# Two attention loops of a decoder: the row of maxima made by GpSimd and TensorE and copied by ScalarE

### What does this kernel compute?

```python
scores = jnp.einsum('bnqh,bnkh->bnqk', q, k) / scale        # scale = sqrt(16)
scores = jnp.where(causal, scores, ...)                     # first loop only
attn = jax.nn.softmax(scores, axis=-1)                      # exp(s - max over k) / sum
ctx = jnp.einsum('bnqk,bnkh->bnqh', attn, v)
```

### Which lines change?

VectorE no longer makes the two parts of the maxima nor copies the turned rows. GpSimd makes the parts (without the sign), the matmul turns them with minus the identity (the bfloat16 identity is loaded with scale -1), and ScalarE copies the result to `mrow` after the exponentials of key tile 1 (causal loop) or 9 (cross loop). In the causal loop the turn stands after unit 7 instead of 3. The ring of banks waits for a semaphore of ScalarE at the places of the turned rows. ScalarE's first copy, `row(0)`, stands behind the splitting of the late keys or queries. GpSimd's reloads of values stand between its parts.

```diff
...
                 for dst, src in env.loads["c"]:
...
-                act.activation(env.cb[:, :], env.cf[:, 0:P], ACT.Copy)
+                act.activation(env.cb[:, :], env.cf[:, 0:P], ACT.Copy, scale=-1.0)
...
                 def read(c, s):
...
     LEAD = U if causal else 5
...
-    BEHIND = 3 if causal else 4
-    rest_after = {(1, BEHIND + 1 + 2 * i): n for i, n in enumerate(keys.rest)} if causal else {}
+    BEHIND = 7 if causal else 4
+    ROW_AT = 1 if causal else 9
+    rest_after = {(1, 4 + 2 * i): n for i, n in enumerate(keys.rest)} if causal else {}
...
     project_at = {3 + 2 * (KD * i + k): (n, k) for i, n in enumerate(LATER) for k in range(KD)}
     split_after = {10 + 4 * i: n for i, n in enumerate(LATER)}
...
     def shift_at(g):
...
         return at(g + 1, BEHIND) + 1 if g < GROUPS - 1 else at(g, U - 1) + 1
+    shift_places = {shift_at(g): g for g in range(GROUPS)}
+    def reduced(place):
+        return place + 1 - sum(at_ <= place for at_ in shift_places)
...
     VLOADS = 1 if NK % P == 0 else 2
...
         s_mq = [sem(f"{name}_mq{u}") for u in range(R)]
...
+        s_step = sem(name + "_step")
         if not causal:
-            s_cuts = sem(name + "_cuts")
-        s_step = sem(name + "_step")
+            s_mx = sem(name + "_mx")
+        s_mrow = sem(name + "_mrow")
...
             def _(sp):
                 def maxima(g, u):
-                    sp.wait_ge(s_1free, shift_at(g) + 1)
+                    sp.wait_ge(s_mrow, g + 1)
                     for odd in range(2):
...
+                by = lambda g: mx[:, g % 2, :].rearrange("p (o c) -> p o c", o=2)
+                def parts(g):
+                    if causal:
+                        pool.wait_ge(s_1free, reduced(at(g, U - 1)))
+                    else:
+                        pool.wait_ge(s_mx, g + 1)
+                    if g:
+                        pool.wait_ge(s_1, shift_at(g - 1) + 1)
+                    pool.tensor_copy(mh[:, :, 0, :], by(g)).then_inc(s_step, 1)
+                    pool.wait_ge(s_step, g + 1)
+                    pool.tensor_tensor(mh[:, :, 1, :], by(g), mh[:, :, 0, :], ALU.subtract).then_inc(s_mh, 1)
                 if not causal:
                     for n in LATER:
                         queries.split.pool_lo(pool, n)
...
                 for g in range(R):
...
                 if not causal:
-                    for g in range(GROUPS - R):
-                        reload_v(g, g % R)
+                    for g in range(GROUPS):
+                        if 2 <= g <= GROUPS - R + 1:
+                            reload_v(g - 2, (g - 2) % R)
+                        parts(g)
                     return
+                parts(0)
                 for n in keys.rest:
                     keys.split.pool_lo(pool, n)
...
                 for g in range(GROUPS):
+                    if g + 1 < GROUPS:
+                        parts(g + 1)
                     for kt in range(KT):
...
                         if kt == 1 and 1 <= g <= GROUPS - R:
...
                 def bank_free(place):
...
                     if place >= R1:
-                        pe.wait_ge(s_1free, place - R1 + 1)
+                        if place - R1 in shift_places:
+                            pe.wait_ge(s_mrow, shift_places[place - R1] + 1)
+                        else:
+                            pe.wait_ge(s_1free, reduced(place - R1))
...
                 def unit(g, u, n, first):
...
-                    pe.matmul(M_PS(g), mh[:, :, :, :].rearrange("p o e c -> p (o e c)"), env.identb,
+                    pe.matmul(M_PS(g), mh[:, :, :, :].rearrange("p o e c -> p (o e c)"), env.minus_identb,
...
                 def scores(g, u, kt, h, first):
...
                         if kt == 0 and before:
                             output(g - 1)
+                        if kt == ROW_AT and g + 1 < GROUPS:
+                            row(g + 1)
+                def row(g):
+                    act.wait_ge(s_1, shift_at(g) + 1)
+                    act.activation(mrow[:, :], M_PS(g), ACT.Copy).then_inc(s_mrow, 1)
...
                     for n in keys.rest:
                         keys.split.act_mid(act, n)
+                    row(0)
...
                 else:
...
                         if n > LATER[0]:
                             queries.split.act_mid(act, n - 1)
                     queries.split.act_mid(act, LATER[-1])
+                    row(0)
...
                 for g in range(1, GROUPS):
...
+                    if causal and g >= 2 and n == 0:
+                        dve.wait_ge(s_mh, g - 1)
...
                     if qt is None:
...
                     else:
...
-                by = lambda g: mx[:, g % 2, :].rearrange("p (o c) -> p o c", o=2)
                 def of_cuts(g):
-                    dve.wait_ge(s_1free, at(g, U - 1) + 1)
-                    dve.tensor_reduce(mx[:, g % 2, :], part[:, g % 2, :, :], AX, ALU.max).then_inc(s_cuts, 1)
-                def high(g):
-                    if causal:
-                        dve.wait_ge(s_1free, at(g, U - 1) + 1)
-                    else:
-                        dve.wait_ge(s_cuts, g + 1)
-                    dve.tensor_scalar(mh[:, :, 0, :], by(g), -1.0, None, ALU.mult).then_inc(s_step, 1)
-                def low(g):
-                    dve.wait_ge(s_step, g + 1)
-                    dve.scalar_tensor_tensor(mh[:, :, 1, :], by(g), -1.0, mh[:, :, 0, :], ALU.mult, ALU.subtract).then_inc(s_mh, 1)
-                def shift(g):
-                    dve.wait_ge(s_1, shift_at(g) + 1)
-                    dve.tensor_copy(mrow[:, :], M_PS(g)).then_inc(s_1free, 1)
+                    dve.wait_ge(s_1free, reduced(at(g, U - 1)))
+                    if g >= 2:
+                        dve.wait_ge(s_mh, g - 1)
+                    dve.tensor_reduce(mx[:, g % 2, :], part[:, g % 2, :, :], AX, ALU.max).then_inc(s_mx, 1)
...
                 for g in range(GROUPS):
                     for n in range(U):
...
                         if g and n == 0 and not causal:
...
-                        if g and n == BEHIND - 3:
-                            high(g - 1)
-                        if g and n == BEHIND - 2:
-                            low(g - 1)
-                        if g and n == BEHIND:
-                            shift(g - 1)
                 if not causal:
...
-                high(GROUPS - 1)
-                low(GROUPS - 1)
-                shift(GROUPS - 1)
...
 def heads_tail(nc, env, name, OT, wo, bo, bv, hb=None):
...
-        env.identb = env.cb[:, :]
+        env.minus_identb = env.cb[:, :]
...
```

### Where does the old version spend its time?

How to read it: one execution, slowest core, us unless ns; L and a number is a source line. 1 busy time by engine, 2 the same in 40 slices (tenths; PEclk the granted TensorE clock), 3 DMA queues, 4 the chain that set the end, 5 groups by cost and what they waited for, 6 DMA issues and landing times. The chain is left out here.

```text
span 1573.0 us, 24784 instructions
## 1 busy us (share of the span) xinstructions
PE 1409.2 (90%) x9358; PEld 761.8 (48%) x9358; DVE 1085.0 (69%) x2384; ACT 741.9 (47%) x995; POOL 332.4 (21%) x393
## 2 busy tenths in 40 slices
PE   6886699989999979758998889999999999999976
PEld 3554478865988876423334412333333333332555
DVE  3988645563212218767884789999999999993447
ACT  2443244421111101325664315777777777778431
POOL 2332120024000026742334420000000000000241
PEclk9998699999999989958999869999999999999998
DMA  9644430016989842674430650332223322220001
GB/s 345 224 147 146 142 86 1 1 47 229 303 278 301 279 132 62 189 208 122 122 89 25 187 167 7 92 91 64 64 66 94 94 63 64 64 63 2 1 1 53
DMA packets 148745, 185.56 MB, mean 118 GB/s; under 512 B 15724, under 2 KB 124800, under 8 KB 148499
## 3 DMA queue, kind: packets, MB, share of 16 engines
q1 hardware_dynamic: 136908, 152.22, 32.4%
q0 software_dynamic: 9200, 29.64, 6.2%
q10 hardware_dynamic: 2518, 2.13, 0.4%
HBM read 129.52 MB, written 54.15 MB: 117 GB/s over the span
## 5 line engine op out<-in xcount | busy, mean ns | idle before, releaser
L1938 DVE TENSOR_REDUCE xa_part<-psum 128x1 f32<-128x512 f32 x768 | 481.2, 682 | 26.0 <-PE psum L1798 24.7
L1897 ACT ACTIVATE xa_P<-psum 128x1024 f32<-128x1024 f32 (+1 forms) x416 | 403.3, 1021 | 138.9 <-PE psum L1822 137.7
L1822 PE MATMUL psum<-sa_Q,xa_K 50*128 50x512 bf16 (+3 forms) x1664 | 262.9, 380 | 4.6 <-DMA sa_Q<-xa_mrow 3.6
L1798 PE MATMUL psum<-xa_K,sa_Q 48*128 48x512 bf16 x768 | 240.9, 397 | 6.0 <-DVE xa_part L1938 4.5
L1838 PE MATMUL psum<-xa_P,xa_V 128*32 128x512 f32 (+1 forms) x1664 | 222.5, 607 | 0.4 <-ACT xa_P L1897 0.4
L1798 PEld LDWEIGHTS psum<-xa_K,sa_Q 48*128 48x128 bf16 x768 | 59.1, 93 | 234.5 <-DVE xa_part L1938 203.4
L1935 DVE CUSTOM_DVE_ANT_0 psum<-psum,cf_sb 128x128 f32<-128x128 f32 (+3 forms) x256 | 119.3, 515 | 32.7 <-PE psum L1798 32.5
L1822 PEld LDWEIGHTS psum<-sa_Q,xa_K 50*128 50x128 bf16 (+3 forms) x1664 | 102.3, 96 | 77.1 <-ACT xa_P L1897 21.1
L1191 PEld LDWEIGHTS psum<-xtT,wgu 128*128 128x128 f32 x992 | 115.5, 192 | 5.8 <-issue 4.6
L1191 PE MATMUL psum<-xtT,wgu 128*128 128x128 f32 x992 | 115.9, 275 | 1.4 <-issue 0.8
L1738 POOL DMA_DIRECT2D xa_V<-vx x16 | 16.7, 1042 | 435.6 <-PE psum L1838 431.1
(11 more groups left out here) (237 smaller groups left out, 2125.9 us busy)
## 6 DMA issues: line engine op xcount, KB each, us to landing
wgu<-in_f_gu SPq DMA_DIRECT2D x31, 1024.0 KB
xa_K<-kx SPq DMA_DIRECT2D x192, 100.1 KB, 5.1
wdn<-in_f_dn SPq DMA_DIRECT2D x31, 512.0 KB
vx<-xv_v SPq DMA_DIRECT2D x48, 256.0 KB, 3.8
xa_V<-vx POOLq DMA_DIRECT2D x16, 768.0 KB, 6.4
sa_Q<-qs SPq DMA_DIRECT2D x64, 96.0 KB, 2.3
sa_K<-ks SPq DMA_DIRECT2D x64, 96.0 KB, 2.3
sa_Q<-qx SPq DMA_DIRECT2D x64, 96.0 KB, 2.3
```

The source lines that it names most:

```text
L1798: last = pe.matmul(out[:, 0:width], hb.q(u)[tile:tile + HALF, to, qt * P:(qt + 1) * P], hb.k(u)[tile:tile + HALF, to, e * BANK:e * BANK + ...
L1822: last = pe.matmul(out(j), hb.k(u)[tile:tile + depth, to, kt * P:kt * P + r], hb.q(u)[tile:tile + depth, to, q0(kt):L], start=(half == 0), ...
L1897: act.activation(Pr[0:r, (u * KT + kt) % PR, h:h + 2, 0:w_], S_PS(p)[0:r, :, 0:w_], ACT.Exp, scale=SCALE).then_inc(s_exp, 1)
L1938: dve.tensor_reduce(part[:, g % 2, col + qt, e:e + 1], src, AX, ALU.max).then_inc(s_1free, 1)
```

### How long did it take before?

| What | Value |
|---|---|
| Time, median of 3 runs (lowest to highest) | 1564.86 us (1563.59 to 1571.62) |
| The profiled execution (its own time is not listed apart from the three above): its span | 1573.0 us |
| Busy over the span: PE, DVE, ACT, POOL | 90%, 69%, 47%, 21% |
| Cross loop, 980 to 1380 us (400 us): PE, DVE, ACT, POOL busy | 394.30, 386.65, 312.60, 19.75 us |
| Cross loop: one group, one ordinary key tile | 32.8 us, 2.49 us |
| Causal loop: one group in its steady part | 8.69 us |
| Causal loop, 740 to 780 us (40 us): PE, DVE, ACT, POOL busy | 36.95, 35.11, 25.13, 15.61 us |
| Granted TensorE clock in both stretches | 1.00 |

### Did it help?

The edit cost 0.58% of the run time.

The changed kernel took 1577.03 us (median of 8 runs, 1572.99 to 1581.97) against 1566.05 us before (8 runs, 1561.71 to 1571.62): ratio 1.0058, 95% interval 1.0035 to 1.0081, some 9 us slower. A second set gave 1578.41 (10 runs) against 1566.45 us (13 runs), ratio 1.0081 (1.0047 to 1.0116). Five of the ten runs of the changed kernel in that set took 1567 to 1573 us and five 1584 to 1586 us; the trace taken there is of one of 1570.77 us, so no trace shows where the slower five spent the difference. The prediction was 1557 us (1550 to 1565).

What follows compares the result with a forecast made beforehand. The prediction took TensorE and VectorE as both nearly full in the cross loop, TensorE nearly as full as VectorE in the causal; 7.5 + 3.5 - 3 = 8 us saved gave 1557 us, range 1550 to 1565 us.

Steps and rivals of the forecast that it cites:

- half a microsecond's net gain: Causal loop: 3.5 us saved in 14 groups, set against 3 us lost at the loop's start.
- 3.5 us saved in the causal loop: Causal loop: VectorE sheds copy and two parts, 0.36 us a group; 0.25 us counted for 14 groups, 3.5 us.
- 3 us lost at the start: Causal loop's start: maxima's DMA waits for ScalarE's copy, SyncE's queue comes free later, delaying values, first exponentials, loads: 3 us.
- 7.5 us saved in the cross loop: Cross loop: earlier parts on GpSimd end TensorE's wait; 6.8 us over 15 groups plus 0.7 us at the first.
- The wait for the parts: Cross loop, once a group: transposing matmul's 0.46 us wait for VectorE's second part should go, GpSimd starting about 1.3 us earlier.
- 0.7 us at the first group: Cross loop's first group: the copy no longer stands behind a reduction, 0.7 us saved.
- 0.45 us a group: Cross loop: 0.45 us of the 0.64 us excess between exponentials comes back in each of 15 groups, 6.8 us.
- The way to the other side: Both loops: TensorE's work limits gains to 1 us; delayed stores and ScalarE's causal copy cost 8 us: 1572 us; slower 0.10.

### Why was the prediction wrong?

Below, "the mark" is ScalarE's last rounding of a whole block of keys ahead of the causal loop; times counted from it compare the same stage of different traces, and a loop ends with its last output copy. Eight traces were taken: two of the kernel before, two of the changed one, and four of kernels between them.

**The main cause.** The causal loop, where I expected half a microsecond's net gain, costs 8 to 12 us: its turning matmul now stands at a place where VectorE and ScalarE wait for TensorE, and the first row of maxima is copied 4 us late, which holds TensorE idle and is followed by two groups at granted clock 0.50. With the change in the cross loop alone the kernel's ratio to before is 0.9965, with both loops 1.0058 and 1.0081. And the loss comes with one line: on the kernel before, moving the turning matmul of the causal loop (and VectorE's copy behind it) from unit 3 to unit 7, nothing else, gives 1.0065 (1.0029 to 1.01), the same steady group of 8.92 us and the same slow start (VectorE's copy then stands behind its own work on the late keys; in the changed kernel ScalarE's stands behind both of its splits of them). Against a run of the kernel before in which the clock rose early, the changed causal loop ends 11.5 us later (171.7 - 160.2): 2.6 us until the first exponential, 1.8 us more in the first group, 4.4 us in the second (13.11 against 8.69), and 12 x 0.23 = 2.8 us in the others. Against the other trace of the kernel before, whose clock fell back, it is 7.8 us (171.7 - 163.9). The cross loop gives 2.9 us back. That leaves 5 to 9 us; the times say 9 to 11 us in one set (by the ratio and by the medians) and 12 to 13 in the other, and what goes beyond 9 us these traces do not explain.

**"3.5 us saved in the causal loop": wrong in sign.** The step was that VectorE's 0.36 us a group would come back in part, as VectorE is nearly full. It comes back not at all: with parts and copy on GpSimd and ScalarE and the matmul after unit 3, the group takes 8.70 us, before 8.69. VectorE waits for TensorE at two units of each group, first at unit 7 (the eighth bank of scores), which TensorE does after eight matmuls with values. From the reduction of unit 0 to that of unit 7 VectorE takes 3.89 us with parts and copy and 3.89 us without; arriving earlier, it waits 0.60 instead of 0.49 us ahead of unit 7, and the rest in small gaps. The waits of 0.49 us stood in the trace of before and I did not count them. And I did not price the new place of the matmul at all: after unit 3 TensorE has time there, since it waits for VectorE; after unit 7 VectorE and ScalarE wait for TensorE, and the matmul of 0.23 us pushes the next scores out: the exponentials of key tiles 1 and 2 start 2.52 us apart instead of 2.19, and the group grows by 0.23 us. That term, 2.8 us over 12 groups, stood in the sum at nothing.

**"3 us lost at the start": first step right, a second one missing.** The first copy, behind ScalarE's last split of the keys, did hold up SyncE's queue: the store behind the maxima's DMA left 2.7 us later, and the first exponential came 2.6 us later (23.8 us after the mark instead of 21.2). What I left out is TensorE's clock after the longer idle stretch that follows. In all eight traces TensorE is at granted clock 0.50 (1.2 GHz) before it falls idle there, and resumes at 0.50. After 3.4 to 5.9 us idle it was granted 1.00 (2.4 GHz) 3.5 to 4.9 us later (five traces). After 6.80, 7.47 and 7.53 us idle it worked at 0.50 for 26 to 29 us, through the first two groups, though busy in every microsecond. With the first copy of ScalarE moved ahead of the second split and nothing else, it came 2.0 us earlier, the first exponential too, the second group fell from 13.1 to 8.92 us, the loop ended 8 to 9 us earlier and the kernel's ratio to before went from 1.0058 to 0.9999. So 2 us of delay cost 8 to 9 us. The Trainium skill (TensorE: Matmul & The Clock Gate, Part 1) says that the clock has these two levels and that the number of slow matmuls differs between runs of the same kernel; the traces agree: the rows show 0.50 and 1.00, and the kernel before took 11.13 us for its second group in one trace and 8.69 in another. That the idle time decides between the early and the late rise is what eight traces suggest, and it is not shown: it was not varied by itself. Why the clock stayed low for 26 to 29 us with TensorE busy throughout stays open.

**"7.5 us saved in the cross loop": mechanism right, size wrong.** The wait for the parts went, as forecast, and the copy found room on ScalarE. The 0.7 us at the first group came too: 0.9 us was measured. But for the others I took 0.45 us a group, and 0.15 us came: behind the wait for the parts stood another, for the reduction that frees the bank (0.21 us of the 0.46 us are left), and the rest turned partly into VectorE's wait for its next unit (0.19 to 0.30 us). Over the groups that is 2.0 us instead of 6.8, as the last two are no shorter at all.

**The way to the other side** named in the prediction, 1572 us, had TensorE's own work setting both loops, and a stall of the exponentials by ScalarE's copy in the causal loop, 0.3 us a group. The first half held in the causal loop, where VectorE's relief gained nothing. Of the second the size was near (0.23 us a group) and the cause not: with the matmul after unit 7 and the copy still VectorE's, the group has the same 8.92 us without ScalarE. The clock at the start stood on neither side.

### What carries over to other kernels?

A small instruction costs what the place where it stands in its engine's order costs. Ask at each place who waits for whom: where TensorE waits for VectorE the transposing matmul was free here (groups of 8.69 and 8.70 us), where VectorE and ScalarE wait for TensorE it cost 0.23 us in every round, about its own duration. Relief for an engine that is "nearly full" was worth nothing here, as it waits for another engine at fixed points of each round; look for its waits on that engine first. And at the start of a loop, 2 us of delay on a path that holds TensorE idle came with a late rise of its clock and cost 8 to 9 us: read the granted clock of the stretch after the gap, not only the gap.

### What did the runs show of the hardware?

TensorE at granted clock 0.50, idle for 3.4 to 5.9 us, then busy, came to 1.00 3.5 to 4.9 us later in five traces, and after 6.8 to 7.5 us idle only 26 to 29 us later in three. Trace by trace, idle and then time at 0.50: 3.41 us and 4.5, 4.44 and 4.1, 4.47 and 3.8, 4.52 and 4.9, 5.88 and 3.5, 6.80 and 26, 7.47 and 26, 7.53 and 29 us. A 128 x 16 copy took GpSimd 0.20 us and the subtraction 0.21 us, VectorE took 0.17 us for each; the chain from the maxima to both parts was 0.76 us long on GpSimd in the cross loop (1203.47 to 1204.23 us), against 2.14 us on VectorE, where a wait and two reductions stood in between (1201.55 to 1203.69 us). ScalarE's copy of 32 x 128 out of PSUM took 0.25 to 0.27 us, VectorE's 0.27 us.
